# Attention and feed-forward layer on one core: last three projections back to back, a third compare group ahead of tile 0's maxima, query transpositions in the even half steps, sums of low halves in pairs

### What is the reference?

```python
imp = (gelu(x @ W1 + b1) @ W2 + b2)[..., 0]
_, idx = top_k(imp, 64); idx = sort(idx)       # K_SEL = 64 of 512 tokens
k, v = split(take(x, idx) @ Wkv)               # 4 heads of 16
k = rope(k, idx); q = rope(x @ Wq, positions)  # 16 heads of 16
scores = where(idx > position, -1e9, q @ k.T * SCALE)
attn = softmax(scores) * sigmoid(imp[idx])
x = layernorm(x + (attn @ v) @ Wo)
g = (x @ gate_w.T) * gate_s                    # 704 wide, ternary weights
u = (x @ up_w.T) * up_s
x = layernorm(x + ((silu(g) * u) @ down_w.T) * down_s)
```

### What does the change do?

- Queries: `qT_mm(g)` for tiles from 3 stands in half step 2g - 2 (it stood in 2g - 3); `qT_mm(0)` stands before the second part of the projection of tile 4.
- Projections of tiles 5 and 6 both stand in half step 0, that of tile 7 in half step 1 ahead of `qT_mm(1)`; before they stood in half steps 0, 1 and 2. `probs_T(0)` stands in half step 1, `weigh(0)` ahead of `scores(2)`.
- Ranking of sequence 1: three of its four compare groups stand ahead of tile 0's maxima on DVE (two before). `rope(1)` on POOL waits for the third group, `rope(3)` for the selection matrix of sequence 1.
- The values' copy out of PSUM is ACT's instead of DVE's.
- High halves of the weights start in half step 2 (0 before). POOL's low halves are put between the norms otherwise: one piece, not two, ahead of `norm1(1)`.
- The six sums of low halves are in pairs in half steps 11, 13 and 15, ahead of ACT's copy of oT (one each in 9 to 14, behind the exponential). The flag's matmul is in half step 16 (15 before) and in another PSUM bank, and `x1_T(4)` no longer waits for it.

```diff
@@ -223,6 +223,8 @@
+        flag_bank = bank[1]
+
         def tok(g):
@@ -232,12 +234,13 @@
         SCORES_AT = -1
-        QT_AT, NORM_LAG, OT_LAG, WO_LAG, LN_LAG, X1T_LAG = -3, 4, 5, 6, 6, 8
+        QT_AT, NORM_LAG, OT_LAG, WO_LAG, LN_LAG, X1T_LAG = -2, 4, 5, 6, 6, 8
         GU_AT = NHT + 1
-        COUNTS_AT, PICK_AT, SELECT_AT, KEYS_AT, MASK_AT = 2, 2, 3, 4, 5
+        PICK_AT, KEYS_AT, MASK_AT = 2, 4, 5
         STEPS = 2 * (G - 1) + X1T_LAG + 1
         SUMS = GU_PIECES + DW_PIECES
-        SUMS_AT, FLAG_AT = 9, 15
+        SUMS_IN = {11: (0, 1), 13: (2, 3), 15: (4, 5)}
+        HIGHS_AT, FLAG_AT = 2, 16
@@ -301,6 +304,7 @@
             engine.wait_ge(s_gatem, b + 1)
+            engine.wait_ge(s_selv, b + 1)
             v4 = sel[:, b, V_AT:V_AT + KVW].rearrange("p (h d) -> p h d", d=HD)
@@ -397,13 +401,12 @@
             pool.wait_ge(s_xlo1, 1)
-            for g in range(2):
-                rope(g)
-            pool.wait_ge(s_ahead, aheads(1, NT // 2 - 1))
+            rope(0)
+            pool.wait_ge(s_ahead, aheads(1, NT - 2))
+            rope(1)
             rope(2)
-            pool.wait_ge(s_ahead, aheads(1, NT - 1))
+            pool.wait_ge(s_S2, NT * NB)
             rope(3)
-            pool.wait_ge(s_S2, NT * NB)
             rope(4)
@@ -415,18 +418,23 @@
-            for piece in range(2):
-                gu_low(piece)
+            def dw_low(piece):
+                low(dw_lo, dw, dw_hi, piece, DW_PIECES, s_dw_hi, s_dw_lo)
+
+            gu_low(0)
             norm1(1)
-            for piece in range(2, GU_PIECES):
-                gu_low(piece)
-            for g in range(2, G):
+            gu_low(1)
+            gu_low(2)
+            norm1(2)
+            gu_low(3)
+            dw_low(0)
+            norm1(3)
+            dw_low(1)
+            for g in range(4, G):
                 if g == G - 1:
...
                 norm1(g)
-                if g < 2 + DW_PIECES:
-                    low(dw_lo, dw, dw_hi, g - 2, DW_PIECES, s_dw_hi, s_dw_lo)
             for n in range(LOWS_BEFORE, NB * NI):
@@ -458,9 +466,16 @@
+            def take_values(b):
+
+                act.wait_ge(s_kc, b + 1)
+                act.wait_ge(s_ks1, b + 1)
+                act.wait_ge(s_ks2, b + 1)
+                act.activation(sel[:, b, V_AT:V_AT + KVW], sel_bank[:, V_AT:V_AT + KVW], ACT.Copy).then_inc(s_selv, 1)
+
             def gate_exp(b):
-                act.wait_ge(s_sel, 2 * b + 1)
+                act.wait_ge(s_sel, b + 1)
                 act.activation(eg[:, b:b + 1], sel[:, b, IMP_AT:IMP_AT + 1], ACT.Exp, scale=-1.0).then_inc(s_eg, 1)
@@ -521,17 +536,20 @@
             take_imp(1)
+            take_values(0)
+            take_qT(0)
             take_qkv(NT)
             gate_exp(0)
-            take_qT(0)
             for step in range(STEPS):
+                if step == 0:
+                    take_qkv(NT + 1)
+                    take_qkv(NT + 2)
+                elif step == 1:
+                    take_qkv(NT + 3)
+                    take_qT(1)
                 g = tile_at(step, QT_AT)
-                if g is not None and g > 1:
+                if g is not None and g > 2:
                     take_qT(g)
-                if NT + 1 + step < G:
-                    take_qkv(NT + 1 + step)
-                if step == 0:
-                    take_qT(1)
                 k = step - PT_LAG
@@ -539,6 +557,10 @@
                                    ACT.Copy).then_inc(s_prT, 1)
+                if step == 2:
+                    take_qT(2)
+                for j in SUMS_IN.get(step, ()):
+                    low_sum(j)
                 g = tile_at(step, OT_LAG)
@@ -554,16 +576,17 @@
                     gate_exp(1)
-                if step < GU_PIECES:
-                    if step == 0:
+                if step == KEYS_AT:
+                    take_values(1)
+                piece = step - HIGHS_AT
+                if 0 <= piece < GU_PIECES:
+                    if piece == 0:
                         act.wait_ge(l_gu, 16)
-                    high(gu_hi, gu, step, GU_PIECES, s_gu_hi)
-                elif step < GU_PIECES + DW_PIECES:
-                    if step == GU_PIECES:
+                    high(gu_hi, gu, piece, GU_PIECES, s_gu_hi)
+                elif 0 <= piece < GU_PIECES + DW_PIECES:
+                    if piece == GU_PIECES:
                         act.wait_ge(l_dw, 16)
-                    high(dw_hi, dw, step - GU_PIECES, DW_PIECES, s_dw_hi)
-                if SUMS_AT <= step < SUMS_AT + SUMS:
-                    low_sum(step - SUMS_AT)
+                    high(dw_hi, dw, piece - GU_PIECES, DW_PIECES, s_dw_hi)
                 g = tile_at(step, X1T_LAG)
@@ -629,7 +652,7 @@
                 v.tensor_copy(sel[:, b, COS_AT:SELW], sel_bank[:, COS_AT:SELW]).then_inc(s_sel, 1)
-                dve.wait_ge(s_sel, 2 * b + 1)
+                dve.wait_ge(s_sel, b + 1)
                 k4 = sel_bank[:, K_AT:K_AT + KVW].rearrange("p (h d) -> p h d", d=HD)
@@ -642,7 +665,6 @@
                                 ks[:, b, :, :].unsqueeze(2).to_broadcast(rep), ALU.add).then_inc(s_krep, 1)
-                v.tensor_copy(sel[:, b, V_AT:V_AT + KVW], sel_bank[:, V_AT:V_AT + KVW]).then_inc(s_sel, 1)
@@ -651,7 +673,6 @@
                 dve.wait_ge(s_eg, b + 1)
-                dve.wait_ge(s_sel, 2 * b + 2)
                 v.tensor_scalar(eg1[:, b:b + 1], eg[:, b:b + 1], 1.0, None, ALU.add).then_inc(s_eg1, 1)
@@ -706,7 +727,7 @@
             topk_own(1)
-            for c in range(NT // 2):
+            for c in range(NT - 1):
                 topk_ahead(1, c)
@@ -714,8 +735,7 @@
                     values(dve, v, 0)
-                    for c in range(NT // 2, NT):
-                        topk_ahead(1, c)
+                    topk_ahead(1, NT - 1)
                 elif step == MASK_AT:
@@ -777,7 +797,7 @@
                     dve.wait_ge(s_flagp, 1)
-                    v.tensor_reduce(flag[:, :], sel_bank[0:1, 0:SUMS], AX.X, ALU.add).then_inc(s_flag, 1)
+                    v.tensor_reduce(flag[:, :], flag_bank[0:1, 0:SUMS], AX.X, ALU.add).then_inc(s_flag, 1)
                 if step >= GU_AT:
@@ -941,7 +961,8 @@
                 pe.wait_ge(s_krep, b + 1)
-                pe.wait_ge(s_sel, 2 * b + 2)
+                pe.wait_ge(s_sel, b + 1)
+                pe.wait_ge(s_selv, b + 1)
                 kr = krep[0:KS, b, :, :, :].rearrange("p k r d -> p (k r d)")
@@ -1019,8 +1040,6 @@
                     pe.wait_ge(s_x1lo, g)
-                if 2 * g + X1T_LAG > FLAG_AT:
-                    pe.wait_ge(s_flag, 1)
                 if g == 0:
@@ -1086,7 +1105,6 @@
             WARM_UP = 11
-            SUMS_AFTER = (FLAG_AT - X1T_LAG) // 2 + 1
             low_halves = None
@@ -1117,36 +1135,44 @@
             key_mm(0)
+            qT_mm(0)
             qkv_mm(NT, (1,))
-            qT_mm(0)
             pe.wait_ge(s_identb, ROW_TILES)
...
             for step in range(STEPS):
-                g = tile_at(step, QT_AT)
-                if g is not None and g > 1:
-                    qT_mm(g)
                 if step == 0:
                     scores(0)
-                if NT + 1 + step < G:
-                    qkv_mm(NT + 1 + step)
-                if step == 0:
+                    qkv_mm(NT + 1)
+                    qkv_mm(NT + 2)
+                elif step == 1:
+                    qkv_mm(NT + 3)
                     qT_mm(1)
-                k = step - PT_LAG
-                if 0 <= k < NHT:
-                    probs_T(k)
-                if step == COUNTS_AT:
+                    probs_T(0)
+                    scores(1)
+                elif step == 2:
                     for c in range(NT):
                         count_mm(1, c)
-                g = tile_at(step, SCORES_AT)
-                if g is not None and g > 0:
-                    scores(g)
+                    qT_mm(2)
+                elif step == 3:
+                    probs_T(1)
+                    weigh(0)
+                    scores(2)
+                    select(1)
+                else:
+                    g = tile_at(step, QT_AT)
+                    if g is not None:
+                        qT_mm(g)
+                    k = step - PT_LAG
+                    if k < NHT:
+                        probs_T(k)
+                    g = tile_at(step, SCORES_AT)
+                    if g is not None:
+                        scores(g)
                 if step == MASK_AT:
...
                 k = step - PV_LAG
-                if 0 <= k < NHT:
+                if 1 <= k < NHT:
                     weigh(k)
-                if step == SELECT_AT:
-                    select(1)
                 g = tile_at(step, OT_LAG)
@@ -1159,8 +1185,8 @@
                     pe.wait_ge(s_lo_sum, SUMS)
-                    pe.wait_ge(s_x1lo, SUMS_AFTER)
-                    mm(sel_bank[0:1, 0:SUMS], ones, lo_sums[:, :], start=True, stop=True).then_inc(s_flagp, 1)
+                    pe.wait_ge(s_sh, NHT)
```

(5 more changed lines are left out.)

### What did one profiled run look like?

How to read it: one execution, slowest core, us unless ns; L and a number is a source line. 1 busy time by engine, 2 the same in 40 slices (tenths; PEclk the granted TensorE clock), 3 DMA queues, 4 the chain that set the end, 5 groups by cost and what they waited for, 6 DMA issues and landing times.

```text
span 109.7 us, 2116 instructions
## 1 busy us (share of the span) xinstructions
PE 98.8 (90%) x681; PEld 80.3 (73%) x681; DVE 77.8 (71%) x195; ACT 66.8 (61%) x143; POOL 60.9 (56%) x99
## 2 busy tenths in 40 slices
PE   5979999839999999996999979999999999999910
PEld 2327867527989988885797969788878787899900
DVE  1089878998979799878397954384635774578882
ACT  5017465357795493839668794925567536786770
POOL 1000009681662696998989932507786444599830
PEclk9999999999999999999999999999999999999997
DMA  2899967400000000000000000000000000000334
GB/s 63 259 405 357 422 245 224 164 0 3 0 0 6 0 0 3 3 6 0 0 0 0 0 6 0 0 0 0 0 6 0 3 0 0 0 9 0 107 132 143
DMA packets 3644, 7.04 MB, mean 64 GB/s; under 512 B 1329, under 2 KB 2609, under 8 KB 3377
## 3 DMA queue, kind: packets, MB, share of 16 engines
q1 hardware_dynamic: 3488, 6.76, 17.4%
q10 hardware_dynamic: 144, 0.14, 0.5%
HBM read 5.85 MB, written 1.05 MB: 63 GB/s over the span
## 4 chain that ended last, share of the span: by engine, by line
PE 63%; POOL 12%; DVE 10%; DMA 5%; issue 4%; ACT 4%; POOLq 0%; DVEq 0%; ACTq 0%
PE bank L994 7%; DMA early<-early_dram 5%; PE middle L1035 5%; PE front L1035 5%; PE bank L1046 5%; PE middle L1046 5%; PE front L1046 5%; PE bank L906 4%; PE front L967 4%; PE bank L1035 4%; PE middle L978 4%; PE bank L916 4%; PE bank L1015 3%; POOL gu_lo L378 3%; PE bank L938 2%
## 5 line engine op out<-in xcount | busy, mean ns | idle before, releaser
L353 POOL TENSOR_TENSOR wqkv<-qraw,table 128x256 f32<-128x256 f32 x8 | 5.7, 716 | 23.6 <-DVE xT_lo L703 15.5
L994 PEld LDWEIGHTS bank<-vblk,prT 128*128 128x128 f32 x128 | 15.5, 191 | 2.2 <-issue 1.7
L994 PE MATMUL bank<-vblk,prT 128*128 128x34 f32 x128 | 16.4, 273 | 0.0
L388 POOL TENSOR_TENSOR hid_lo<-sh,hid_hi 128x512 fp32r<-128x512 f32 x7 | 9.0, 1291 | 6.7 <-ACT hid_hi L480 6.7
L732 DVE TENSOR_REDUCE nmax<-front 128x16 f32<-128x1024 f32 x8 | 9.8, 1222 | 2.7 <-PE front L967 2.7
L739 DVE TENSOR_TENSOR sh<-front,nmax 128x512 f32<-128x512 f32 x16 | 10.3, 686 | 0.3
L540 ACT ACTIVATE prT<-middle 128x512 f32<-128x512 f32 x16 | 9.5, 595 | 1.5 <-PE middle L978 1.3
L554 ACT ACTIVATE pr<-sh 128x512 f32<-128x512 f32 x16 | 10.1, 629 | 0.5 <-DVE sh L739 0.5
L978 PE MATMUL middle<-const,pr 128*128 128x128 f32 x64 | 9.7, 273 | 0.0
L1015 PE MATMUL bank<-wo,oT 128*128 128x256 f32 x32 | 8.8, 397 | 0.0
L967 PE MATMUL front<-kblk,qT 64*128 64x256 f32 x64 | 8.3, 379 | 0.5 <-ACT qT L459 0.5
(11 more groups left out here) (143 smaller groups left out, 266.5 us busy)
## 6 DMA issues: line engine op xcount, KB each, us to landing
ffn_mem<-gu_dram SPq DMA_DIRECT2D x1, 1408.0 KB, 8.7
xT_mem<-xT_dram SPq DMA_DIRECT2D x2, 512.0 KB, 6.4
xT_mem<-x_dram SPq DMA_DIRECT2D x1, 1024.0 KB, 4.9
out_dram<-ffn_mem SPq DMA_DIRECT2D x8, 128.0 KB, 1.7
ffn_mem<-dw_dram SPq DMA_DIRECT2D x1, 768.0 KB, 9.8
const<-const_dram SPq DMA_DIRECT2D x1, 451.5 KB, 6.6
wqkv<-wqkv_dram SPq DMA_DIRECT2D x1, 384.0 KB, 5.9
wo<-wo_dram SPq DMA_DIRECT2D x1, 256.0 KB, 7.7
```

What stands on the lines that cost most here:

```text
L994: last = mm(pv_bank[:, at:at + 2 * (HD + 1)], prT[:, k % 3, j, :], vblk[:, g // NT, kv, :, :], start=True, stop=True)
```

### How long did it take before?

| what | us |
|---|---|
| median of 3 runs | 112.84 |
| lowest and highest run | 111.67, 113.12 |
| the profiled execution, its own time | 111.46 |
| its span in the trace | 109.7 |
| busy PE, PEld, DVE, ACT, POOL | 98.8, 80.3, 77.8, 66.8, 60.9 |

### What did the forecast say?

From 18 to 70 us TensorE's queue was taken as the bound. Gains of 0.6 + 1.0 + 0.2, about 1.8 us, were taken as 1.7 us (1.5%): 111.1 us, between 109.6 and 112.9.

### What happened to the run time?

New time over old: 1.0112, so slower.

| | before | after |
|---|---|---|
| median, us | 112.86 (20 runs) | 113.75 (20 runs) |
| ratio to before, 95% interval | | 1.0112 (1.0076 to 1.0149) |
| span of the profiled execution, us | 109.7 | 111.3 |

The account below looks back on a forecast made before the run.

Parts of the forecast that it names:

- The work on PE is the same, so time can come only from its waits: PE's queue, 18 to 70 us: four waits in reach, 0.47, 1.85, 0.99 and 0.56 us, together 3.9 us.
- The strongest way to a slower kernel: Late rotations of tiles 1 to 3 and ACT's paired sums hold PE longer: 2 us more wait, giving 113.4 us.
- the first 2.3 us: PE's waits for tile 0's transposed queries (0.47 us) and tile 2's rotated queries (1.85 us); about 0.6 us of gain kept.
- The two new waits for rotations: PE waits some 0.7 us for tile 1's rotation on POOL and about 1 us for tile 3's.
- The 0.99 us for the norm: PE's wait for POOL's norm of tile 1 goes entirely, as one low-half piece, not two, stands ahead: 1.0 us gained.
- At the flag 0.56 us goes, the paired sums cost 0.4: PE's wait ahead of the flag's matmul goes; half step 15's paired sums delay oT's copy about 0.4 us: 0.2 us gained.

### Why was the prediction wrong?

The main cause: with the query transpositions at the start of the even half steps, PE runs them directly behind the transpositions of the attention's output, and both write the same PSUM bank. PE stood through ACT's copy between them, about 0.76 us for each of tiles 4 to 7, 3.0 us in all. With the four transpositions in the same places but in another bank the kernel took 110.08 us instead of 113.75 (3.1 us less than the lower of the two groups of times of the changed kernel, near 113.2), and the scores of tiles 3 and 7 came 3.04 us closer together.

- **The work on PE is the same, so time can come only from its waits.** Right as far as it goes: 98.3 us of matmuls against 98.8. The prediction then added up the waits that exist in the profile of before and those that late rotations create. The step that failed is what it left out: it did not ask, for each operation that moves, what stands right ahead of it in its new place and whether the two share a buffer. The diff, read with the kernel, shows it without any trace: the offset -2 puts `qT_mm` at the head of the half step whose predecessor ends in `o_T`, and both name `oT_bank`. The trace before has the price too: from the start of such a pair of transpositions (55.36) to the end of ACT's copy of it (55.82 + 0.38) it is 0.84 us, where PE's next operation followed after 0.26, so near 0.6 us for each tile. The Trainium skill, page "PSUM — Partial Sum Buffer", section "PSUM bank collisions raise a hardware error", says to guard PSUM "by bank × quadrant", not by address. By that rule the two, which both cover all 128 partitions, could not run side by side in different columns of the one bank either; no run here tried that. The Trainium skill, page "Perfetto Trace Analysis", section "Matmuls", says that independent groups should rotate through different banks, so that the copy out of one overlaps the next. The run with another bank agrees: from the start of the first pair of transpositions to the probabilities' it took 0.47 us in place of 1.22.
- **The strongest way to a slower kernel was named as late rotations and paired sums.** Both were there and neither decided. With only the transpositions of tiles 5 to 7 put back to the odd half steps, rotations and sums as changed, the kernel took 110.91 us, 1.3% less than before the change (0.5 to 2.1; 0.7% less where the lower groups of times are compared). With only those three moved in the kernel before, it took 113.86 us, 0.8% more (0.1 to 1.4). The estimate that went with this way was off too: 2 us more than 111.1 is 113.1, not 113.4, and 113.4 lay outside the stated range, which ended at 112.9. That it stands near the measured 113.75 is luck.
- **Of the first 2.3 us about 0.6 is kept.** The trace gives 0.1; the new order of the first half steps was not run alone. The scores of tile 3 started 0.36 us earlier, and 0.22 us of that is a query transposition that now comes behind them. The two new waits for rotations were foreseen, near 0.7 and 1 us, and are 0.5 and 0.7. Not foreseen: PE waits 0.7 us for tile 1's shifted scores, in a place where the projections, now done already, filled the time before, and 0.3 us for the fourth compare group:

```profile
24.64 0.44 PE L936 MATMUL bank<-const,qr 128*128 128x128 f32 x2 [0.52 <-POOL qr L362]
...
27.44 0.24 PE L914 MATMUL bank<-ones_b,ahead 128*128 128x1 bf16 x4 [0.28 <-DVE tied L638]
...
29.89 0.39 PE L981 MATMUL front<-identb,maskT 64*128 64x512 bf16 x2 [0.66 <-DVE sh L759]
...
33.17 0.44 PE L936 MATMUL bank<-const,qr 128*128 128x128 f32 x2 [0.72 <-POOL qr L362]
```

  These are rows of the kernel after. Their sum is 2.2 us, against 2.3 us of waits in the same stretch before. Work brought forward fills one gap and leaves another where it used to be.
- **The 0.99 us for the norm goes entirely.** Right. With POOL's order alone changed in the kernel before, PE transposed tile 1's rows 1.15 us earlier. The kernel got only some 0.8 to 1.0 us faster (span 108.9 us for 109.7, ratio 0.9909), as 0.4 us came back as a longer wait ahead of the flag.
- **At the flag 0.56 us goes, the paired sums cost 0.4.** Half right. The wait ahead of the flag's matmul is gone and the projection of tile 5 waits 0.29 us for oT. But the flag is now ready only at 70.85 us in the trace after, when the feed-forward part is about to begin:

```profile
70.71 0.14 DVE L800 TENSOR_REDUCE flag<-front 1x1 f32<-1x6 f32 x1
...
71.54 0.70 PE L1054 MATMUL front<-xT_hi,gu_hi 128*128 128x512 f32 x2 [0.20 <-issue]
```

  Its first matmul starts 0.62 us after the start of the operation before it, where that distance was 0.17 us before. From the scores of tile 7 to that matmul it took 11.29 us, 0.29 more than before, not 0.2 less. That the read of the flag costs the 0.45 us was not tested alone.

The sum as it came out from tile 3 to tile 7: four waits at 0.75 us, plus 0.22 us of moved work, less 1.15 us at the norm, is 2.07 us; the trace has 24.99 - 22.94 = 2.05. Without the shared bank the change is worth about what was forecast for all of it, 1.5% less: with another bank the kernel took 1.9% less than before (1.1 to 2.7), 1.4% between the lower groups of times, and the span was 1.7 us shorter. That this meets the 1.7 us forecast is in part luck, as its terms came out otherwise: the scores of tile 3 start 0.68 us earlier than in the kernel before (0.22 us of it moved work, and 0.32 us more than in the changed kernel, though nothing differs between the two up to there); from tile 3 to tile 7 it gains 0.99 us, from there to the first feed-forward matmul it loses 0.29, and behind it, where nothing was forecast, it gains 0.32.

### What carries over to other kernels?

When an operation moves in an engine's queue, write down its new neighbour and the buffer that each writes; two short operations that were fine half a step apart wait out the copying engine (here 0.75 us each time) when they meet in one PSUM bank. A trace of the kernel before can't show such a wait, since it does not exist yet; only the diff and the buffers that the kernel names can. And when a bound queue is reordered to fill a gap, look for the gap that the moved work leaves where it stood.

### What was not expected of the hardware?

- A turn of one PSUM bank between TensorE and ScalarE for a 128x256 f32 copy: the copy is 0.38 us, but the wait was about 0.75 us. In the timeline after, PE's first two transpositions ended at 56.50, the copy ran from 56.53 to 56.91 and the second two started at 57.05.
- The releaser that a row names can be the wrong one of two. The wait at tile 4 is put down to POOL in the kernel after, though that tile's rotation had ended at 35.52 us:

```profile
34.78 0.74 POOL L362 TENSOR_TENSOR qr<-wqkv,qs 128x256 f32<-128x256 f32 x1
...
37.93 0.38 ACT L569 ACTIVATE oT<-bank 128x256 f32<-128x256 f32 x1 [1.45 <-PE bank L936]
...
38.45 0.41 PE L936 MATMUL bank<-const,qr 128*128 128x128 f32 x2 [0.57 <-POOL qr L362]
```

  With the queries transposed into another bank, and POOL's order untouched, the wait was gone, so it was the copy of oT here too.
- The kernel before gives times near 111.6 and near 113.0 us. In one profiled execution with only the three query transpositions moved, the granted clock was 0.50, the lower of its two levels (1.2 GHz), from 26 to 28 us, behind a PE wait of 1.84 us that ended at 24.76, and the scores of tile 3 came 1.5 us later than in the kernel before (37.13 against 35.62). Busy times and granted clock (the third number from the end) of that execution:

```profile
24.00:26.00 2.00, 1.24 (x6) 1.24 (x7) 1.90 (x9) 1.58 (x3) 0.71 (x1) 0.79 0.00 0
26.00:28.00 2.00, 2.00 (x10) 1.39 (x10) 1.08 (x4) 0.91 (x3) 0.84 (x2) 0.50 0.02 4
28.00:30.00 2.00, 2.00 (x14) 1.57 (x11) 0.95 (x1) 0.84 (x2) 1.32 (x3) 0.86 0.00 0
```

  The profiled execution of the kernel before had the same wait of 1.85 us and kept the full clock, so the wait does not always bring it. That this is what parts the two groups of times was not tested, but the groups differ in their mean granted clock in every kernel that shows both: 0.992 to 0.998 and 0.971 to 0.985 in the changed kernel, 0.998 to 1.000 and 0.971 to 0.973 with POOL's order alone changed. The two profiled executions, 1.5% apart (109.7 and 111.3 us), were both of the lower group; the medians of the two lower groups are 1.4% apart, and the ratio of 1.1% is over both groups.
